# Attention of one transformer layer on eight cores: bias matmuls over 128 rows, and the row sums of a head in one batch

## The diff under test

The bias operands (rku, rqu) are laid out with one block of 128 rows per head: the head's 32 rows keep their data, the other 96 are zero. They are cleared once by VectorE before their loads. The bias matmuls now run over all 128 rows, without tile positions. The matmuls for the row sums are taken out of the chunk loop and run one after another at the end of each head. To make room, the query buffer holds 8 heads and is loaded twice in each group, the output buffer holds 4 heads, and the scores in SBUF have 3 buffers for 4.

```diff
--- before.py
+++ after.py
@@ -898,13 +898,13 @@
                 kfm = sb("p4_kfm", [128, NKV * S], BF16)
                 vsb = sb("p4_vsb", [128, NTT * 512], BF16)
                 rqs = sb("p4_rqs", [128, 3 * S], BF16)
-                rku = sb("p4_rku", [128, 3 * S], BF16)
-                rqu = sb("p4_rqu", [128, S], BF16)
+                rku = sb("p4_rku", [128, NGH * S], BF16)
+                rqu = sb("p4_rqu", [128, 4 * S], BF16)
                 rksh = sb("p4_rksh", [128, S], BF16)
                 masks = sb("p4_masks", [128, 4 * 512], F32)
-                qg = sb("p4_qg", [128, NH * 512], BF16)
+                qg = sb("p4_qg", [128, 8 * 512], BF16)
                 ptb = sb("p4_ptb", [128, 16 * 512], BF16)
-                ogs = sb("p4_ogs", [128, NH * 512], BF16)
+                ogs = sb("p4_ogs", [128, 4 * 512], BF16)
                 sums_sb = sb("p4_sums", [1, 2 * 512], F32)
                 recip = sb("p4_recip", [1, 2 * 512], F32)
                 rb_sb = sb("p4_rbsb", [128, 2 * 512], F32)
@@ -917,6 +917,7 @@
                 sm_ps = SP.enter_context(nc.psum_tensor("p4_sm", [1, 512], F32))
                 rb_ps = SP.enter_context(nc.psum_tensor("p4_rb", [128, 512], F32))
 
+                eMz = sem("eMz")
                 with nc.Block("p4b") as block:
                     @block.sync
                     def _(sync):
@@ -924,14 +925,27 @@
                         eR.inc(16)
                         for dst, src_hd, n, w in (
                             (kfm, spk_h, NKV, S), (vsb, spv_h, 1, NTT * 512),
-                            (rqs, sprqs_h, 3, S), (rku, sprku_h, 3, S),
-                            (rqu, sprqu_h, 1, S), (rksh, sprksh_h, 1, S),
+                            (rqs, sprqs_h, 3, S), (rksh, sprksh_h, 1, S),
                         ):
                             if n == 1:
                                 src_ap = _ap(src_hd, 0, [[w, 128], [1, w]])
                             else:
                                 src_ap = _ap(src_hd, 0, [[w, 128], [128 * w, n], [1, w]])
                             sync.dma_start(out=dst[:, :], in_=src_ap).then_inc(eR.h, 16)
+                            eR.inc(16)
+                        sync.wait_ge(eMz.h, 1)
+                        for h in range(NGH):
+                            oc, l = h // 4, h % 4
+                            sync.dma_start(
+                                out=rku[32 * l:32 * (l + 1), h * S:(h + 1) * S],
+                                in_=_ap(sprku_h, oc * 128 * S + 32 * l * S,
+                                        [[S, 32], [1, S]])).then_inc(eR.h, 16)
+                            eR.inc(16)
+                        for h in range(4):
+                            sync.dma_start(
+                                out=rqu[32 * h:32 * (h + 1), h * S:(h + 1) * S],
+                                in_=_ap(sprqu_h, 32 * h * S,
+                                        [[S, 32], [1, S]])).then_inc(eR.h, 16)
                             eR.inc(16)
                         sync.wait_ge(ePs.h, 1)
                         sync.dma_start(out=btmp[0:1, 80:92],
@@ -944,6 +958,10 @@
 
                     @block.vector
                     def _(vector):
+                        vector.memset(rku[:, :], 0.0)
+                        vector.memset(rqu[:, :], 0.0)
+                        vector.drain()
+                        vector.memset(btmp[0:1, 240:241], 0.0).then_inc(eMz.h, 1)
                         vector.tensor_tensor(
                             _ap(rqmax2, 0, [[6, 4], [2, 3]]),
                             _ap(rqmax2, 0, [[6, 4], [2, 3]]),
@@ -1022,12 +1040,14 @@
 
                 eC = sem("eC"); eEv = sem("eEv"); eEx = sem("eEx"); eAV = sem("eAV")
                 eSm = sem("eSm"); eB2 = sem("eB2"); eSv = sem("eSv"); eNo = sem("eNo")
-                eQl = sem("eQl"); eSp = sem("eSp")
-                scr = sb("p4_scr", [128, 4 * 1024], F32)
+                eQl = sem("eQl"); eSp4 = [sem(f"eSp{i}") for i in range(4)]
+                scr = sb("p4_scr", [128, 3 * 1024], F32)
                 for g in range(NG):
                     nch = 4 * g + 4
                     with nc.Block(f"p4g{g}") as block:
                         base_eC = eC.v
+                        base_eQl = eQl.v
+                        base_eSp4 = [x.v for x in eSp4]
                         base_eEv = eEv.v
                         base_eEx = eEx.v
                         base_eAV = eAV.v
@@ -1041,18 +1061,27 @@
                             sync.dma_start(
                                 out=qg[:, :],
                                 in_=_ap(spq_h, g * NH * 128 * 512,
-                                        [[512, 128], [128 * 512, NH], [1, 512]]),
+                                        [[512, 128], [128 * 512, 8], [1, 512]]),
                             ).then_inc(eQl.h, 16)
                             eQl.inc(16)
                             for h in range(NH):
+                                if h == 7:
+                                    sync.wait_ge(eAV.h, base_eAV + 8)
+                                    sync.dma_start(
+                                        out=qg[:, :],
+                                        in_=_ap(spq_h, (g * NH + 8) * 128 * 512,
+                                                [[512, 128], [128 * 512, 8], [1, 512]]),
+                                    ).then_inc(eQl.h, 16)
+                                    eQl.inc(16)
                                 sync.wait_ge(eNo.h, base_eNo + h + 1)
                                 sync.dma_start(
                                     out=_ap(spo_h, h * 128 * S + g * 512,
                                             [[S, 128], [1, 512]]),
-                                    in_=ogs[:, h * 512:(h + 1) * 512],
-                                ).then_inc(eSp.h, 16)
-                                eSp.inc(16)
-                            sync.wait_ge(eSp.h, eSp.v)
+                                    in_=ogs[:, (h % 4) * 512:(h % 4 + 1) * 512],
+                                ).then_inc(eSp4[h % 4].h, 16)
+                                eSp4[h % 4].inc(16)
+                            for x in eSp4:
+                                sync.wait_ge(x.h, x.v)
 
                         @block.tensor
                         def _(tensor):
@@ -1065,10 +1094,11 @@
                                 mm.then_inc(eB2.h, 1)
                                 eB2.inc()
 
-                            tensor.wait_ge(eQl.h, eQl.v)
                             ich = 0
                             for h in range(NH):
                                 kv = h // 4
+                                if h % 8 == 0:
+                                    tensor.wait_ge(eQl.h, base_eQl + 16 * (h // 8 + 1))
                                 if h >= 2:
                                     tensor.wait_ge(eNo.h, base_eNo + h - 1)
                                 hbase = ich
@@ -1081,51 +1111,42 @@
                                     last = tensor.matmul(
                                         sc_ps[:, po:po + 512],
                                         kfm[:, kv * S + j * 128: kv * S + (j + 1) * 128],
-                                        qg[:, h * 512:(h + 1) * 512],
+                                        qg[:, (h % 8) * 512:(h % 8 + 1) * 512],
                                         start=True, stop=(h >= NGH))
                                     if h < NGH:
-                                        oc, l = h // 4, h % 4
+                                        oc = h // 4
                                         last = tensor.matmul(
                                             sc_ps[:, po:po + 512],
-                                            rku[l * 32:(l + 1) * 32,
-                                                oc * S + j * 128: oc * S + (j + 1) * 128],
-                                            rqs[l * 32:(l + 1) * 32,
-                                                oc * S + g * 512: oc * S + (g + 1) * 512],
-                                            start=False, stop=(h >= 4),
-                                            tile_position=(32 * l, 0))
+                                            rku[:, h * S + j * 128: h * S + (j + 1) * 128],
+                                            rqs[:, oc * S + g * 512: oc * S + (g + 1) * 512],
+                                            start=False, stop=(h >= 4))
                                     if h < 4:
                                         last = tensor.matmul(
                                             sc_ps[:, po:po + 512],
-                                            rqu[h * 32:(h + 1) * 32, j * 128:(j + 1) * 128],
-                                            rksh[h * 32:(h + 1) * 32, g * 512:(g + 1) * 512],
-                                            start=False, stop=True,
-                                            tile_position=(32 * h, 0))
```

(29 more changed lines are left out.)

## What the kernel has to compute

```python
def _layernorm(x, axis=-1, eps=1e-5):
    m = jnp.mean(x, axis=axis, keepdims=True)
    v = jnp.var(x, axis=axis, keepdims=True)
    return (x - m) / jnp.sqrt(v + eps)

# E, H, KVH, D = 2048, 16, 4, 128;  HG, R, SYM, VAN = 12, 32, 4, 4;  S = 2048
# _L0_attn_ref
        q = (x @ Wq.T).reshape(B, S, H, D).transpose(0, 2, 1, 3)
        k = (x @ Wk.T).reshape(B, S, KVH, D).transpose(0, 2, 1, 3)
        v = (x @ Wv.T).reshape(B, S, KVH, D).transpose(0, 2, 1, 3)
        q = _rms_norm(q, q_norm_w)
        k = _rms_norm(k, k_norm_w)
        q, k = _rope(q, k)
        rep = H // KVH
        k = jnp.repeat(k, rep, axis=1)
        v = jnp.repeat(v, rep, axis=1)
        Rq = (x @ Wrq.T).reshape(B, S, HG, R).transpose(0, 2, 1, 3)
        Rk = (x @ Wrk.T).reshape(B, S, HG, R).transpose(0, 2, 1, 3)
        bias = jnp.einsum('bhsr,bhtr->bhst', Rq, Rk)
        sym = bias[:, :SYM]
        sym = (sym + sym.transpose(0, 1, 3, 2)) * 0.5
        bias = jnp.concatenate([sym, bias[:, SYM:]], axis=1)
        bias = bias * graph_scale[None, :, None, None]
        bias = jnp.concatenate([bias, jnp.zeros((B, VAN, S, S), bias.dtype)], axis=1)
        scale = 1.0 / np.sqrt(D).astype(np.float32)
        scores = jnp.einsum('bhsd,bhtd->bhst', q, k) * scale + bias
        causal = jnp.tril(jnp.ones((S, S), bool))
        scores = jnp.where(causal[None, None], scores, jnp.finfo(scores.dtype).min)
        attn = jax.nn.softmax(scores, axis=-1)
        out = jnp.einsum('bhst,bhtd->bhsd', attn, v)
        out = out.transpose(0, 2, 1, 3).reshape(B, S, E)
        return out @ Wo.T
...
# _L0_ffn_ref, INTER = 5632
        g = jnp.einsum('th,ih->ti', xf, gate_w) * gate_s
        u = jnp.einsum('th,ih->ti', xf, up_w) * up_s
        hdn = jax.nn.silu(g) * u
        out = jnp.einsum('ti,hi->th', hdn, down_w) * down_s
...
    x = L0_attn_x                      # (8, 2048, 2048)
    xn = _layernorm(x, axis=-1)
    s = _L0_attn_ref(xn, ...)
    g = _silu(_L0_ffn_ref(xn, ...))
    x = x + s * g
```

## The kernel as it stood

| what | value |
|---|---|
| time, median of 3 runs | 5278.06 us (5163.65 to 5426.53) |
| time of the profiled execution | 5170.38 us |
| span of its slowest core (core 3) | 5168.6 us |
| spans of the 8 cores | 5128.5 to 5168.6 us |
| mean granted TensorE clock, by core | 0.796 to 0.801 |
| TensorE busy | 4203.6 us, 81% of the span |
| VectorE busy | 1156.6 us, 22% |
| ScalarE busy | 876.8 us, 17% |
| first to last store of an attention head's output | 3208.1 to 4759.8 us |

### Its profile

One profiled execution on the slowest core, in us unless ns is written; L12 is line 12 of the kernel. 1 busy time (PEld: TensorE's weight loads), 2 busy tenths in 40 slices (PEclk: granted clock), 3 DMA queues, 4 the chain that ended last, 5 costly groups with the idle time before them and its releaser, 6 DMA issues. The chain is left out here.

```text
span 5168.6 us, 38946 instructions; the slowest of 8 cores (5128.5 to 5168.6 us)
## 1 busy us (share of the span) xinstructions
PE 4203.6 (81%) x15274; PEld 1499.5 (29%) x15274; DVE 1156.6 (22%) x1400; ACT 876.8 (17%) x862; POOL 315.4 (6%) x311
## 2 busy tenths in 40 slices
PE   2667577768999988899999895789799889996974
PEld 1222122223444433344444341111111111111433
DVE  7032133330000000000000001333333433334005
ACT  2120122220000000000000001322222322223112
POOL 0000000001111100111111000000000000000000
PEclk9979777779999999899999996555655655557996
DMA  3202421207787645578775453000000000001448
GB/s 131 45 6 23 104 30 28 31 19 76 74 80 76 65 74 81 74 74 80 75 75 68 78 77 112 12 23 6 24 3 5 6 20 3 4 3 55 57 84 266
DMA packets 546949, 287.87 MB, mean 56 GB/s; under 512 B 456787, under 2 KB 528468, under 8 KB 539732
## 3 DMA queue, kind: packets, MB, share of 16 engines
q0 software_dynamic: 498480, 162.55, 29.3%
q1 hardware_dynamic: 48292, 122.82, 7.1%
HBM read 397.53 MB, written 50.33 MB: 87 GB/s over the span
## 5 line engine op out<-in xcount | busy, mean ns | idle before, releaser
L856 PE MATMUL p_dps<-p_hfm,p_dwb 128*128 128x512 bf16 x2816 | 625.5, 385 | 82.7 <-ACT p_gout L874 59.6
L784 PE MATMUL p_gps<-xn_fm,p_gwb 128*128 128x512 bf16 x2816 | 626.4, 381 | 41.5 <-DMA p_uwb<-wu 41.5
L791 PE MATMUL p_ups<-xn_fm,p_uwb 128*128 128x512 bf16 x2816 | 622.1, 379 | 0.0
L1211 ACT ACTIVATE p_ptb<-p_scr,st_bnegb 128x1024 bf16<-128x1024 f32 x320 | 367.2, 1148 | 1045.7 <-DVE p_scr L1178 644.7
L1081 PE MATMUL p_sc<-p_qg,p_kfm 128*128 128x512 bf16 x640 | 359.7, 577 | 148.4 <-DVE p_ogs L1154 101.7
L817 DVE SCALAR_TENSOR_TENSOR p_hfm<-p_ups,c_ups,p_sg 128x1024 bf16<-128x1024 f32 x88 | 113.0, 1284 | 1502.9 <-ACT p_sg L806 1502.9
L856 PEld LDWEIGHTS p_dps<-p_hfm,p_dwb 128*128 128x128 bf16 x2816 | 277.5, 99 | 430.7 <-issue 112.5
L784 PEld LDWEIGHTS p_gps<-xn_fm,p_gwb 128*128 128x128 bf16 x2816 | 276.4, 98 | 377.9 <-issue 48.6
L791 PEld LDWEIGHTS p_ups<-xn_fm,p_uwb 128*128 128x128 bf16 x2816 | 275.5, 98 | 332.3
L1178 DVE COPY p_scr<-p_sc 128x512 f32<-128x512 f32 x384 | 262.2, 691 | 393.0 <-PE p_sc L1088 187.6
L670 PE MATMUL p_qps<-xn_fm,p_wbuf 128*128 128x512 bf16 x1024 | 266.4, 426 | 41.9 <-DMA p_wbuf<-wq 41.9
(11 more groups left out here) (134 smaller groups left out, 2519.0 us busy)
## 6 DMA issues: line engine op xcount, KB each, us to landing
p_gwb<-wg POOLq DMA_DIRECT2D x88, 512.0 KB, 6.3
p_uwb<-wu POOLq DMA_DIRECT2D x88, 512.0 KB, 8.1
p_dwb<-wd POOLq DMA_DIRECT2D x88, 512.0 KB, 5.7
p_xt<-x SPq DMA_DIRECT2D x32, 1024.0 KB, 7.6
y<-p_outb SPq DMA_DIRECT2D x16, 1024.0 KB, 11.4
p_wbuf<-wq POOLq DMA_DIRECT2D x16, 512.0 KB, 6.4
sp_q<-p_qout SPq DMA_DIRECT2D x64, 128.0 KB, 1.8
sp_g<-p_gout SPq DMA_DIRECT2D x32, 256.0 KB, 3.5
```

The source lines that it names most:

```text
L784: tensor.matmul(gps[:, po + q4 * 512:po + (q4 + 1) * 512], gw_[:, ec * 128:(ec + 1) * 128], xn_cols(ec, hh * 1024 + q4 * 512, 512), start= ...
L791: mm = tensor.matmul(ups[:, po + q4 * 512:po + (q4 + 1) * 512], uw_[:, ec * 128:(ec + 1) * 128], xn_cols(ec, hh * 1024 + q4 * 512, 512), s ...
L856: mm = tensor.matmul(dps[:, oc4 * 1024 + q4 * 512: oc4 * 1024 + (q4 + 1) * 512], wv_[:, oc4 * 128:(oc4 + 1) * 128], hfm[:, ic * 1024 + q4 ...
L1211: scalar.activation(ptb[:, j0 * 512:(j0 + 2) * 512], scr[:, (pr % 4) * 1024:(pr % 4) * 1024 + 1024], AF.Exp, bias=bneg_b[:, col:col + 1]). ...
```

## Measured

Faster: a run takes 7.6% less time than it did.

The kernel with the change takes 4867.19 us in the median of 10 runs (4762.53 to 5218.63), the kernel before 5204.78 us (5163.65 to 5519.62). The ratio is 0.9238, with a 95% interval from 0.9184 to 0.9292: 7.6% faster. In 6 of the 10 runs after the change one die or both ran at a lower clock, which lifts that median; the ratio leaves such runs out, and the undisturbed runs took 4763 to 4806 us.

What follows compares the result with a forecast made beforehand. The prediction took TensorE to bound the attention stage, at 1.2 GHz in biased heads. From 5170 us it took 360 us for biased chunks and added 30 us of costs: 4840 us, range 4620 to 5120.

Steps and rivals of the forecast that it cites:

- Main cause: Attention stage, biased heads: 32-row bias matmuls hold TensorE at 1.2 GHz; full-height matmuls let it reach 2.4 GHz.
- the gain of a biased head: Attention stage: a biased head falls from 40 to about 28 us, 0.75 us per chunk, 360 us for 480 biased chunks.
- the pace: Heads without a bias before the change: 28 matmuls in 10 us, so a chunk of three takes 1.07 us.
- the batch of sums: End of each biased head: the row sums issued together take 4 to 8 us.
- the end of the head: Biased head, after its sums: some 6 us, in which the clock may dip again.
- The loop term: Chunk loop of a biased head: 16 chunks at the upper clock level take 17 us.
- The sum: Whole kernel: 5170 us of the profiled execution - 360 + 30 = 4840 us.
- The clearing: Clearing of the bias operands: 44 us at a copy's 691 ns, perhaps 20 us in fact, partly behind the loads.
- The second query load: Query loads in attention: the second stalls head 8, the first gets shorter, some 10 us in all.
- Heads without a bias: Last heads in attention, already up to 2.4 GHz at about 23 us each: they gain little.
- The other side: Attention: clock stays at 1.2 GHz, leaving only costs and lost overlap, about 5230 us; chance 0.08 for slower.
- a loss of overlap between the two bias matmuls: Heads with two bias matmuls per chunk: their overlap is lost, counted within the 5230 us, no size of its own.

## Afterwards

### Why the prediction was right

**Main cause.** The prediction said that the bias matmuls on 32 rows hold TensorE at 1.2 GHz, and that with 128 rows, 96 of them zero, the biased heads run at 2.4 GHz. This is what the runs show. The attention stage of core 3 (from the first to the last store of a head's output) took 1551.7 us before and 1147.2 us after the change. With the bias matmuls put back on 32 rows and nothing else, it took 1479.2 us again and the kernel 5118 us; with 128 rows but the sums put back into the chunk loop it took 1195.6 us and the kernel 4836 us, against 5171 us for the kernel before in the same runs. So the rows are the main part, and the batch a small one. The granted clock over 100 us of biased heads in group 3 was 0.52 before, 0.93 after the change, 0.57 with 32 rows put back and 0.89 with the sums put back. With 32 rows put back the clock rose to 0.94 while TensorE ran a batch of one-column sums over 128 rows. It fell at the start of the next head and stayed at 0.50, with TensorE busy nearly all the time; the kernel with 128 rows has the same fall, and is back at 1.00 after 4 us.

The clock isn't the whole of what the rows bring. A matmul next to one of another height starts 0.1 us late (see below), and in the kernel with 32 rows put back each of the 480 biased chunks has two such changes. Halving them, by issuing the chunks in pairs, took 57.4 us off the stage. All of them would then be worth about 115 us at that clock. Of the 332 us of the stage between 32 and 128 rows (1479.2 and 1147.2 us) that leaves some 217 us for the clock, both as estimates from that one run. The prediction had the clock alone.

The late starts are not what holds the clock down, as far as the runs can tell: with the 32-row matmuls issued in pairs, so half as many changes of height, the clock stayed at 0.60, and with as many changes, but of width, it was 0.89. No run has matmuls on 32 rows without any change of height. Nor is it where the 32 rows lie: the clock was 0.50 in heads 4 and 8 of group 3 before, whose bias matmuls stand at row 0, as in the others. Whether it's the number of rows or the issue as a row tile wasn't tried apart. Nor is it a matter of steps in the share of rows, as far as two points tell: with 64 rows it was 0.57, as with 32. The Trainium skill ("TensorE: Matmul & The Clock Gate", section "What's actually happening") says that the gate goes by how busy TensorE has been recently. The trace agrees only if matmuls on part of the rows don't count in full: in the traces TensorE was busy 94.02 of 100 us before at a clock of 0.52, and 73.77 of 100 us after at 0.93.

**The step that was mis-sized: the gain of a biased head.** The prediction took a biased head of group 3 from 40 to 28 us: 17 us for a loop of 16 chunks at the pace of the last heads before the change (28 matmuls in 10 us), 4 to 8 us for the batch of sums and some 6 us for the end of the head. The loop term was right: the 48 matmuls from the first score to the last product with V took 17.1 us. The batch and the end of the head took 3.6 and 3.0 us, so 6.6 us where 10 to 14 were put, and the head 23.7 us. The 40 us were the mean of two kinds of head, neither of which took 40. With one bias matmul in a chunk a head took about 37.6 us before and 23.4 to 25.0 us after. With two it took 44.9 and 44.8 us before and 26.1 and 25.5 us after, 19 us less where the prediction gives every biased head 12. The sum had 360 us for the biased heads. Measured are 412.1 us for the four groups with the longer query waits in them, so about 433 us without these. Nor is the gain for a biased chunk one number: it was 0.48 us in group 0, whose heads have four chunks and are mostly waits at their ends, and 0.85 to 0.93 us in the others, where the prediction had 0.75 us for all.

**Where luck helped: the pace.** The loop took the predicted 17 us for other reasons than the pace of 28 matmuls in 10 us that it was taken from. In that window TensorE was busy 8.03 of 10 us, and its matmuls started 0.22 us apart where sizes didn't change and 0.31 us where they did. After the change there are no changes of size in the loop, and 48 matmuls 0.22 us apart would take 10.6 us. The rest of the 17.1 us are the 4 us at the lower level at the start of the head and waits for the exponentials.

**A mechanism that the prediction didn't have: late weight loads.** A matmul whose weights are of another height or width than those before it doesn't get them loaded ahead. At 1.2 GHz that is 0.53 us from start to start and 0.43 us without, at 2.4 GHz 0.31 and 0.22 us. The kernel before had four such changes in each chunk of a biased head, the kernel after has none in the loop. The Trainium skill ("TensorE: Matmul & The Clock Gate", section "Step-by-step: what each phase is for") says that loads are pulled ahead of running matmuls when the row groups don't conflict or the load goes to a background buffer. The traces agree for loads of the same size, which start 0.39 us ahead of their matmul at 1.2 GHz, and show that a load of another size starts only with its matmul.

**What the batch of sums brought.** The prediction gave it no gain of its own. With the sums back in the chunk loop, one column wide, the stage took 48 us more (1195.6 for 1147.2 us). The batch isn't what helps, the width is: with the sums in the loop but with 128 columns of ones, so that all matmuls of the loop have one size, the stage took 1111.6 us and the kernel 4757 us.

**Costs.** The clearing was put at 20 us, a figure that no row before the change gives. The two clearings took 20.5 and 6.9 us, partly behind the loads, and the preparation grew by 16.0 us. The second query load was put at 10 us in all, and TensorE waits 68.0 us for queries in place of 46.7, which is 21 us. Heads without a bias were said to gain little, and in group 3 they take 22.8 to 24.4 us where they took 23.0 to 23.7 us.

**Where the rest of the possible gain went.** With faster matmuls the loop no longer waits for TensorE alone: its products with V wait 195.2 us for the exponentials of ScalarE in the stage, 45.8 us before. That is why a chunk with three matmuls of 0.22 us takes about 0.9 us and not 0.65, and why a head with one bias matmul in a chunk (23.4 to 25.0 us) now takes hardly more than one without a bias (22.8 to 24.4 us). No engine is full here: over 100 us of biased heads TensorE is busy 73.77 us, VectorE 53.04 and ScalarE 41.34. ScalarE in turn idles 687.6 us of the stage until VectorE's copies come. So what is left looks like the length of the chain from a chunk's scores to its product with V, three chunks later; a longer distance between the two wasn't tried.

**The other side.** The case that was named, zeros that don't count as work or a batch that holds the clock down, priced at 5230 us, didn't come about: rows of zeros did raise the clock, and it is 1.00 in the batch. The price of that case also had a loss of overlap between the two bias matmuls of heads 0 to 3. There was none to lose: before the change the second started 0.40 us after the first (4277.50 and 4277.90 us), no sooner than after any matmul of its own size at 1.2 GHz.

**The sum.** Predicted were 5170 - 360 + 20 + 10 = 4840 us; with the measured terms it is 5170 - 433 + 16 + 21 = 4774 us, and the undisturbed runs took 4763 to 4806 us. The terms are those of core 3, which was 25 us shorter still in stages that the change doesn't touch, while the kernel's time is that of its slowest core. The term that was mis-sized is the gain of the biased heads, short by 73 us.

### What to carry to other kernels

Where TensorE is busy and the granted clock still reads 0.5, look at the height of its matmuls before looking for gaps: padding a contraction of 32 to 128 rows with zeros costs no TensorE time, since a matmul of 512 columns takes as long on 32 rows as on 128 (0.60 and 0.61 us in the trace at 1.2 GHz), and here the padding without the batch took 335 us off 5171. Then look for weights that change in height or width from one matmul to the next, and give all of a loop the same size, also a row sum, by 128 columns of ones in place of one. After that, expect the next engine in the chain to show up as the wait.

### What the runs showed of the hardware that was not expected

- A weight load of another size than the one before it isn't started ahead: 0.53 for 0.43 us from one matmul to the next at 1.2 GHz, 0.31 for 0.22 us at 2.4 GHz, in rows (32 or 64 for 128) as in columns (1 for 128).
- Matmuls on one column of weights over 128 rows keep the clock up (1.00 in the batch, 0.89 with them in the loop), matmuls on 32 or 64 rows among the others don't (0.57).
- After the change the output projection of two cores of eight ran at a clock of 0.83 for most of it, while the others had 1.00. Windows of 100 us in it, core 3 and core 4:

```profile
core 3: us, PE busy (x) PEld busy (x) DVE busy (x) ACT busy (x) POOL busy (x), PEclk, DMA share, GB/s
4500.00:4600.00 100.00, 100.00 (x465) 45.30 (x463) 0.00 (x0) 13.06 (x7) 6.85 (x6) 1.00 0.38 37
...
core 4: us, PE busy (x) PEld busy (x) DVE busy (x) ACT busy (x) POOL busy (x), PEclk, DMA share, GB/s
4500.00:4600.00 100.00, 99.29 (x382) 41.84 (x389) 0.00 (x0) 11.20 (x6) 6.86 (x6) 0.83 0.34 32
```

  From its first to its last matmul the projection took cores 4 and 5 264 and 262 us, and the other six 222 to 224 us. So it cost core 4 about 40 us. It hardly moved the kernel's time, since core 7, which began the stage 38 us later and ran it at 1.00, ended at 4803.2 us against 4804.6 us for core 4. Before the change no core showed it in that stage. With the one-column sums in the loop cores 4 and 5 did (265 and 268 us), and with bias matmuls on 64 rows cores 6 and 7 (267 and 268 us, a clock of 0.81 over 50 us of it); the four other kernels had none. The Trainium skill ("TensorE: Matmul & The Clock Gate", section "Seeing it yourself") tells of a limit on peak current at 13/16 of the clock, 0.81, for a whole die once three of its cores run dense matmuls. The number agrees; the rest doesn't, since each time it was one pair of cores and the other two of the die had 1.00, and before the change all eight cores ran the projection densely at 1.00. What sets it off here wasn't tried and is open.
